# Pairwise bilinear features on one core: eight batch blocks of 128 columns in place of two halves of 512

## The chip, the cores and the metric

One core of a Trainium2 chip runs the whole program in one launch. The metric is device time in microseconds, the median of the runs shown; the profile is one further execution of the same program. The engines are called PE (TensorE matmul), PEld (its weight loads), DVE (VectorE), ACT (ScalarE), POOL (GpSimd) and SP (SyncE), as in the profile.

## What is computed

```
e[b, f, :] = tbl_f[ids[b, f]]                   # b < 1024, f < 32, 64 numbers each
z[b, f]    = sum_d e[b, f, d]
o[b, p]    = e[b, i_p, :] @ K[p] @ e[b, j_p, :] # the 496 pairs i < j, K[p] is 64x64
h = relu([z, o, dense] @ W_top1 + b1)           # 544 -> 512
h = relu(h @ W_top2 + b2)                       # 512 -> 256
y = h @ W_top3                                  # 256 -> 1
```

All of it is fp32.

## The kernel before

**Gathers.** Two fields make a *pair* m (fields 2m and 2m+1, 128 rows once transposed). POOL gathers by index, 128 batch rows of one field per indirect DMA (L250), so a pair of 512 batch columns takes eight gathers into one of four slots of `x_nat`. PE transposes each 128x128 piece into `xt_ps` (L333), a single PSUM bank, and ACT copies the pair to `x2` (L262). PE may not write the next pair to `xt_ps` before that copy (the wait on `s_x2` at L329). Pairs come in falling order of m, half by half: 32 of them.

**Units.** A unit (a, m) multiplies the fields of pair a with four 64x64 kernel matrices: one matmul uses rows 0 to 63 of the array (L345), the other rows 64 to 127 (L353); they write the two banks of one of three PSUM slots `t_ps`, 512 columns each. Units with m = None pair a field with its neighbour and need a shifted copy of x (`x_other`, L270). fp32 makes of every matmul two passes, so a unit is two passes on either half of the array. DVE multiplies the slot by x_j into one of eight slots `prod` (L307). There are 128 units to a half. PE waits for DVE to free the slot it used three units ago (L343).

**Sums.** A *round* (L368) sums two units' products over the 64 rows of each field, with four matmuls of a 32-column selector into the four column groups of `z_ps`; 16 rounds fill a z tile, which ACT copies to SBUF (L276). *Embedding sums* (L377) do the same to x itself, once per half, in `xt_ps`.

**Order.** PE, ACT and DVE run in the order of one list, `plan`, that build() writes with assumed costs: a pair is due when the clock of the plan passes FIRST + EVERY * (n + 1); otherwise the next unit, if its pairs have been planned; and two rounds whenever four units are ahead of them by more than SUM_LAG. Each engine works its own list strictly in order and waits on semaphores. After the last unit come layer 1 of half 0, the last rounds, layer 1 of half 1, layers 2 and 3 (L399 to L435).

Of the kernel before, what the change touches and what calls it, by code (L numbers as in the profile page):

```python
# [4 lines left out]
PART = 128  # L5
B = 1024
# [7 lines left out]
BT = HB // PART  # L14
ROWS = 32
# [3 lines left out]
def unit_order():  # L19


    order = []
    for a in range(NF - 1, -1, -1):
        order += [(a, m) for m in range(a + 1, NF)]
        if a % 2 == 0:
            order.append((a, None))
    return order


UNIT_LIST = unit_order()  # L30
# [3 lines left out]
ROUNDS = UNITS // A_ROUND  # L34
ROUNDS_A_Z = ROWS // 2
Z_TILES = ROUNDS // ROUNDS_A_Z + 1
# [20 lines left out]
def z_row(t):  # L57

    u, r = t // TILES_A_CHUNK * K_CHUNK + t % K_CHUNK, t % TILES_A_CHUNK // K_CHUNK
    rnd, c = u // A_ROUND, 2 * (u % A_ROUND) + r  # L60
    return rnd // ROUNDS_A_Z, ROWS * c + 2 * (rnd % ROUNDS_A_Z)


def build(nc, ids, tables, kmat, dense_t, w1, b1, w2, b2, w3, out):
# [5 lines left out]
    P_SLOTS = 8  # L70
    X_SLOTS = 4
    O_SLOTS = 2
    N1, N2 = H1 // PART, H2 // PART
    OTHER_LEAD = 4
    SUM_LAG = 2
    SUM_ROUNDS = 2

    with ExitStack() as ctx:
# [7 lines left out]
        x2 = sb("x2", [PART, NF, B])  # L86
# [4 lines left out]
        x_other = sb("x_other", [PART, O_SLOTS, HB])  # L91
        x_nat = sb("x_nat", [PART, X_SLOTS, BT, 2 * D])
# [36 lines left out]

        GATHERED = 16 * 2 * BT  # L130
        PAIRS = HALVES * NF
        ALL_UNITS = HALVES * UNITS
        ALL_ROUNDS = HALVES * ROUNDS
        ALL_INNER = [u for u in range(ALL_UNITS) if UNIT_LIST[u % UNITS][1] is None]

        def unit_of(u):
            return u // UNITS, UNIT_LIST[u % UNITS]
# [4 lines left out]
        def pairs_needed(u):  # L142
            h, (a, _) = unit_of(u)
            return h * NF + NF - a
# [3 lines left out]
        FIRST, EVERY, UNIT, PAIR, ROUND = 12.0, 10.4, 0.95, 0.7, 1.0  # L148
        plan = []
        now, units, rounds, pairs, others = 0.0, 0, 0, 0, 0  # L150
        while units < ALL_UNITS:
            if pairs < PAIRS and now >= FIRST + EVERY * (pairs + 1):
# [3 lines left out]
                if pairs % NF == 0:  # L156
                    plan.append(("embedding sums", pairs // NF - 1))
                    now += 4 * ROUND
            elif pairs_needed(units) <= pairs:
# [7 lines left out]
                if units - SUM_LAG >= A_ROUND * (rounds + SUM_ROUNDS):  # L167
                    for _ in range(SUM_ROUNDS):
                        plan.append(("sum", rounds))
                        rounds += 1  # L170
                        now += ROUND
            else:
                while units >= A_ROUND * (rounds + 1):
                    plan.append(("sum", rounds))
                    rounds += 1
                now = FIRST + EVERY * (pairs + 1)
        plan.append(("layer 1", 0))
        while rounds < ALL_ROUNDS:
            plan.append(("sum", rounds))
            rounds += 1  # L180


        z_order = []
        for what, n in plan:
            if what == "sum" and n % ROUNDS_A_Z == ROUNDS_A_Z - 1:
                z_order.append((n // ROUNDS, n % ROUNDS // ROUNDS_A_Z))
            elif what == "embedding sums":
                z_order.append((n, LAST_Z))

        def z_done(h, zt):  # L190
            return z_order.index((h, zt)) + 1
# [24 lines left out]
        def _(sp):  # L216
# [7 lines left out]
            for h in range(HALVES):  # L224

                sp.wait_ge(s_zout, z_done(h, LAST_Z))
# [8 lines left out]
        def _(pool):  # L235
# [4 lines left out]
            for n in range(PAIRS):  # L240
                h, m = pair_m(n)
# [4 lines left out]
                for r in range(2):  # L246
                    f = 2 * m + r
                    for bt in range(BT):
                        at = (h * BT + bt) * F + f
                        nc.gpsimd.indirect_dma_start(  # L250
                            x_nat[:, slot, bt, D * r:D * r + D], None, tables[f],
# [4 lines left out]
        def _(act):  # L256
            act.dma_start(ids_all[:, :], ids).then_inc(s_ids, 16)
            for what, n in plan:
                if what == "pair":
                    h, m = pair_m(n)  # L260
                    act.wait_ge(s_xt, n + 1)
                    nc.scalar.copy(x2[:, m, cols(h)], xt_ps[:, :]).then_inc(s_x2, 1)  # L262
                elif what == "other":
                    h, (a, _) = unit_of(n)
                    k = ALL_INNER.index(n)
# [4 lines left out]
                    nc.scalar.copy(x_other[D:PART, k % O_SLOTS, :], x2[0:D, a + 1, cols(h)]).then_inc(s_other, 1)  # L270
                elif what == "embedding sums":
                    act.wait_ge(s_xsum, n + 1)
                    nc.scalar.copy(z_sb[:, LAST_Z, cols(n)], xt_ps[:, :]).then_inc(s_zout, 1)
                elif what == "sum" and n % ROUNDS_A_Z == ROUNDS_A_Z - 1:
                    act.wait_ge(s_sum, n + 1)
                    nc.scalar.copy(z_sb[:, n % ROUNDS // ROUNDS_A_Z, cols(n // ROUNDS)], z_ps[:, :])\  # L276
                        .then_inc(s_zout, 1)
# [12 lines left out]
        def _(dve):  # L290
# [5 lines left out]
            for u in range(ALL_UNITS):  # L296
                h, (a, m) = unit_of(u)
                if u >= P_SLOTS:

                    dve.wait_ge(s_sum, (u - P_SLOTS) // A_ROUND + 1)  # L300
                dve.wait_ge(s_t, u + 1)
                if m is None:
                    xj = x2[:, a:a + 2, cols(h)]
                else:
                    xj = x2[:, m:m + 1, cols(h)].broadcast_to([PART, 2, HB])
                view = lambda t: t.rearrange("p (t b) -> p t b", b=HB)
                nc.vector.tensor_tensor(view(prod[:, u % P_SLOTS, :]), view(t_ps[:, u % T_SLOTS, :]), xj,  # L307
                                        ALU.mult).then_inc(s_prod, 1)
# [13 lines left out]
        def _(pe):  # L322
            def pair(n):
                h, m = pair_m(n)
                slot = n % X_SLOTS
                pe.wait_ge(s_gather[slot], GATHERED * (n // X_SLOTS + 1))
                if n > 0:

                    pe.wait_ge(s_x2, n)  # L329
                    if n % NF == 0:  # L330
                        pe.wait_ge(s_zout, z_done(h - 1, LAST_Z))
                for bt in range(BT):
# [3 lines left out]
            def unit(u):  # L336
                h, (a, m) = unit_of(u)
                k = u % UNITS
                if h == 0 and k % K_CHUNK == 0:
                    pe.wait_ge(s_k[k // K_CHUNK], 16)  # L340
                pe.wait_ge(s_x2, pairs_needed(u))
                if u >= T_SLOTS:
                    pe.wait_ge(s_prod, u - T_SLOTS + 1)  # L343
                at = slice(k * PART, k * PART + PART)
                nc.tensor.matmul(t_ps[:, u % T_SLOTS, 0:HB], k_sb[0:D, at], x2[0:D, a, cols(h)],  # L345
                                 start=True, stop=True)
                second = x2[D:PART, a, cols(h)]
                if m is None:

                    n = ALL_INNER.index(u)  # L350
                    pe.wait_ge(s_other, n + 1)
                    second = x_other[D:PART, n % O_SLOTS, :]
                nc.tensor.matmul(t_ps[:, u % T_SLOTS, HB:2 * HB], k_sb[D:PART, at], second,  # L353
                                 start=True, stop=True).then_inc(s_t, 1)
# [4 lines left out]
            def sum_round(g):  # L359
                k = g % ROUNDS_A_Z  # L360
                pe.wait_ge(s_prod, A_ROUND * (g + 1))
                if k == 0 and g > 0:

                    before = g // ROUNDS_A_Z - 1
                    pe.wait_ge(s_zout, z_done(before // LAST_Z, before % LAST_Z))
                for c in range(2 * A_ROUND):
                    u = A_ROUND * g + c // 2
                    last = nc.tensor.matmul(z_ps[ROWS * c:ROWS * c + ROWS, :], selector(k),  # L368
                                            prod[:, u % P_SLOTS, c % 2 * HB:c % 2 * HB + HB],
# [3 lines left out]
            def embedding_sums(h):  # L373
                pe.wait_ge(s_x2, (h + 1) * NF)
                for m in range(NF):
                    k, c = m // 4, m % 4
                    last = nc.tensor.matmul(xt_ps[ROWS * c:ROWS * c + ROWS, :], selector(k), x2[:, m, cols(h)],  # L377
# [3 lines left out]
            def layer_1(h):  # L381

                order = [zt for hb, zt in z_order if hb == h]
# [106 lines left out]
```

## Time and profile before

| | us |
|---|---|
| median of 3 runs (lowest, highest) | 496.08 (495.63, 496.25) |
| the profiled execution: its own time | 495.78 |
| its span, first to last instruction | 494.0 |
| PE busy / DVE / POOL / ACT in the span | 446.4 / 302.0 / 242.4 / 40.0 |

What lies around the span is 495.78 - 494.0 = 1.8 us. In the timeline a row is a merged group of instructions with its start and length; a matmul's length runs past the start of the next one, since matmuls are pipelined, so work on PE is best read from start to start.

### The profile page before, as it was taken

The page shows a single profiled execution, that of the slowest core. Times are in us where ns is not written, and L with a number is a line of the kernel's source. Part 1 is how long each engine was busy: PE and PEld are TensorE (multiplying, and loading weights), DVE is VectorE, ACT ScalarE, POOL GpSimd, SP SyncE. Part 2 cuts the span into 40 slices and gives each one's busy share as a digit, 9 for nine tenths or more (in the row PEclk, how much of TensorE's full clock was granted, in tenths as well). Part 3 has the DMA queues.
Part 4 walks back from the last instruction along what each step waited for, and adds up shares of the span by engine and source line. Part 5 has one row for each costly group of instructions (what it writes and reads, how often), then busy time and mean ns, then how long its engine had stood idle before and what let it go on. Part 6 is the DMA issues. An engine that isn't in the chain of part 4 may idle for free.

```text
span 494.0 us, 5934 instructions
## 1 busy us (share of the span) xinstructions
PE 446.4 (90%) x2360; PEld 155.7 (32%) x2360; DVE 302.0 (61%) x267; ACT 40.0 (8%) x66; POOL 242.4 (49%) x261
## 2 busy tenths in 40 slices
PE   0047788988999999999999999999999999999998
PEld 0012222322333333333333333332333333333442
DVE  0012466666777748777787777775878888851001
ACT  1001000000001000100110001000100000000111
POOL 5777777777777777777777777720000000000000
PEclk9999899999999999999999999999999999999999
DMA  8951111111111111111111111100000000000000
GB/s 323 386 197 27 26 27 28 27 29 27 28 27 28 25 30 28 27 29 28 27 28 26 27 26 29 29 11 4 1 0 1 0 2 0 1 1 0 0 0 0
DMA packets 11452, 19.20 MB, mean 39 GB/s; under 512 B 4865, under 2 KB 4993, under 8 KB 11298
## 3 DMA queue, kind: packets, MB, share of 16 engines
q0 software_dynamic: 8192, 8.40, 7.4%
q1 hardware_dynamic: 3090, 10.30, 5.5%
q8 instruction: 19, 0.31, 0.3%
q10 hardware_dynamic: 144, 0.13, 0.1%
q14 instruction: 7, 0.06, 0.0%
HBM read 18.81 MB, written 0.00 MB: 38 GB/s over the span
## 4 chain that ended last, share of the span: by engine, by line
PE 81%; POOL 9%; issue 5%; DVE 3%; DMA 1%; ACT 0%; DVEq 0%
PE t_ps L345 43%; PE z_ps L368 22%; POOL x_nat L250 9%; PE t_ps L399 5%; PE xt_ps L333 3%; DVE prod L307 2%; PE t_ps L426 2%; PE xt_ps L377 1%; PE t_ps L353 1%; PE xt_ps L399 1%; PE z_ps L399 1%; DMA ids_all<-in_ids 1%; PE t_ps L435 1%; PE xt_ps L426 1%; ACT x L262 0%
## 5 line engine op out<-in xcount | busy, mean ns | idle before, releaser
L307 DVE TENSOR_TENSOR prod<-t_ps,x 128x1024 f32<-128x1024 f32 x256 | 296.5, 1216 | 141.5 <-PE t_ps L353 141.5
L250 POOL DMA_INDIRECT x_nat<-in_tbl,ids_all x256 | 241.9, 945 | 81.1 <-issue 77.7
L345 PE MATMUL t_ps<-x,k_sb 64*128 64x512 f32 x512 | 248.4, 618 | 6.5 <-ACT x L262 3.5
L353 PE MATMUL t_ps<-x,k_sb 64*128 64x512 f32 x480 | 235.2, 620 | 0.0
L345 PEld LDWEIGHTS t_ps<-x,k_sb 64*128 64x128 f32 x512 | 86.9, 189 | 146.4 <-issue 142.6
L368 PE MATMUL z_ps<-prod,select 128*32 128x512 f32 x1024 | 125.2, 602 | 6.7 <-DVE prod L307 6.7
L353 PEld LDWEIGHTS t_ps<-x,k_sb 64*128 64x128 f32 x480 | 81.3, 189 | 0.0
L368 PEld LDWEIGHTS z_ps<-prod,select 128*32 128x32 f32 x1024 | 26.1, 109 | 96.9 <-DVE prod L307 62.0
L333 PE MATMUL xt_ps<-ident,x_nat 128*128 128x128 f32 x128 | 22.4, 300 | 30.5 <-DMA x_nat<-in_tbl,ids_all 30.5
L262 ACT COPY x<-xt_ps 128x512 f32<-128x512 f32 x32 | 18.8, 586 | 268.1 <-PE xt_ps L333 268.1
L333 PEld LDWEIGHTS xt_ps<-ident,x_nat 128*128 128x128 f32 x128 | 14.3, 148 | 55.9 <-issue 40.9
L318 DVE TENSOR_SCALAR k_sb<-t_ps,b_sb 128x512 f32<-128x512 f32 x5 | 3.8, 751 | 37.2 <-PE t_ps L399 24.9
L399 PE MATMUL t_ps<-z_sb,w_sb 128*128 128x512 f32 x60 | 26.2, 594 | 0.0
L353 PE MATMUL t_ps<-x_other,k_sb 64*128 64x512 f32 x32 | 17.7, 635 | 0.0
L276 ACT COPY z_sb<-z_ps 128x512 f32<-128x512 f32 x8 | 4.7, 586 | 144.9 <-PE z_ps L368 144.9
L399 PEld LDWEIGHTS t_ps<-z_sb,w_sb 128*128 128x128 f32 x60 | 11.3, 190 | 14.7 <-issue 14.7
L426 PE MATMUL t_ps<-k_sb,w_sb 128*128 128x512 f32 x24 | 10.5, 592 | 0.0
L270 ACT COPY x_other<-x 64x512 f32<-64x512 f32 x16 | 9.7, 616 | 0.3
L377 PE MATMUL xt_ps<-x,select 128*32 128x512 f32 x64 | 7.3, 595 | 1.4 <-ACT x L262 1.4
L426 PEld LDWEIGHTS t_ps<-k_sb,w_sb 128*128 128x128 f32 x24 | 4.6, 190 | 5.7 <-issue 5.7
L353 PEld LDWEIGHTS t_ps<-x_other,k_sb 64*128 64x128 f32 x32 | 5.6, 195 | 0.0
L318 DVE TENSOR_SCALAR k_sb<-z_ps,b_sb 128x512 f32<-128x512 f32 x1 | 0.8, 751 | 7.8 <-PE z_ps L399 7.8
(24 smaller groups left out, 32.9 us busy)
## 6 DMA issues: line engine op xcount, KB each, us to landing
k_sb<-in_kmat SPq DMA_DIRECT2D x16, 512.0 KB, 10.6
x_nat<-in_tbl,ids_all POOLq DMA_INDIRECT x256, 2.4
w_sb<-in_w SPq DMA_DIRECT2D x1, 1280.0 KB, 15.0
w_sb<-in_w SPq DMA_DIRECT2D x1, 512.0 KB, 15.1
ids_all<-in_ids ACTq DMA_DIRECT2D x1, 128.0 KB, 3.9
z_sb<-in_dense_t SPq DMA_DIRECT2D x2, 32.0 KB, 1.7
b_sb<-in_b SPq DMA_DIRECT2D x1, 2.0 KB, 16.6
b_sb<-in_b SPq DMA_DIRECT2D x1, 1.0 KB, 16.3
```

Source lines behind the costliest of these rows:

```text
L250: nc.gpsimd.indirect_dma_start(x_nat[:, slot, bt, D * r:D * r + D], None, tables[f], bass.IndirectOffsetOnAxis(ap=ids_all[:, at:at + 1], a ...
L262: nc.scalar.copy(x2[:, m, cols(h)], xt_ps[:, :]).then_inc(s_x2, 1)
L270: nc.scalar.copy(x_other[D:PART, k % O_SLOTS, :], x2[0:D, a + 1, cols(h)]).then_inc(s_other, 1)
L307: nc.vector.tensor_tensor(view(prod[:, u % P_SLOTS, :]), view(t_ps[:, u % T_SLOTS, :]), xj, ALU.mult).then_inc(s_prod, 1)
L333: last = nc.tensor.transpose(xt_ps[:, bt * PART:bt * PART + PART], x_nat[:, slot, bt, :], ident[:, :])
L345: nc.tensor.matmul(t_ps[:, u % T_SLOTS, 0:HB], k_sb[0:D, at], x2[0:D, a, cols(h)], start=True, stop=True)
L353: nc.tensor.matmul(t_ps[:, u % T_SLOTS, HB:2 * HB], k_sb[D:PART, at], second, start=True, stop=True).then_inc(s_t, 1)
L368: last = nc.tensor.matmul(z_ps[ROWS * c:ROWS * c + ROWS, :], selector(k), prod[:, u % P_SLOTS, c % 2 * HB:c % 2 * HB + HB], start=(k == 0) ...
L377: last = nc.tensor.matmul(xt_ps[ROWS * c:ROWS * c + ROWS, :], selector(k), x2[:, m, cols(h)], start=(k == 0), stop=(k == NF // 4 - 1))
L399: last = nc.tensor.matmul(bank(q), w1_sb[:, zt, n * PART:n * PART + PART], z_sb[:, zt, cols(h)], start=(zt == order[0]), stop=(zt == order ...
L426: last = nc.tensor.matmul(bank(q), w2_sb[:, k, n * PART:n * PART + PART], h1_sb[:, k, cols(h)], start=(k == 0), stop=(k == N1 - 1))
L435: last = nc.tensor.matmul(bank(q)[0:1, :], w3_sb[:, k:k + 1], h2_sb[:, k, cols(h)], start=(k == 0), stop=(k == N2 - 1))
```

## The change

The batch is cut into eight blocks of W = 128 columns instead of two of 512. Everything that had one item per half now has one per block:

- A pair is 128 columns: two gathers, one transpose, one ACT copy of 128x128. There are 128 pairs. `x_nat` has 16 such slots; `x2` keeps two blocks, so ACT waits before it copies the first pair of block b until all products and the embedding sums of block b-2 are done.
- Four units go together as a *super*: eight matmuls of 128 columns, four to each bank of a slot, each with its own weights. The number of supers over all blocks (8 x 32 = 256), the DVE elements per slot and the matmuls of a round stay as they were. Units are put into supers in the order of a, and sorted by m, so that DVE can take consecutive m in one instruction; a super whose m have no common step takes two (`runs`).
- `prod` has 16 slots; rounds come in batches of 4, 3, 3, 3 and 3 instead of 2. A block has 16 rounds, one generation of `z_ps`, and ACT copies it as four pieces of 128 columns.
- Embedding sums come once per block, with 128 columns. Layers 1 to 3 stay on 512 columns.
- The plan's clock has new figures (FIRST, EVERY, PAIR), pairs are held back until the block before the last is through, and waiting for a pair no longer flushes pending rounds.

```diff
+W = 128
+BLOCKS = B // W
+CHUNKS = W // PART
+SUB = HB // W
+def super_order():
+    order, main, inner = [], [], []
     for a in range(NF - 1, -1, -1):
+        for m in range(a + 1, NF):
+            main.append((a, m))
+            if len(main) == SUB:
+                order.append(sorted(main, key=lambda unit: unit[1]))
+                main = []
         if a % 2 == 0:
-            order.append((a, None))
+            inner.insert(0, (a, None))
+            if len(inner) == SUB:
+                order.append(inner)
+                inner = []
     return order
+S = len(SUPERS)
-ROUNDS = UNITS // A_ROUND
+ROUNDS = S // A_ROUND
+GENS = ROUNDS // ROUNDS_A_Z
+Z_TILES = GENS * SUB + 1
+def runs(ms):
+    found = []
+    for j, m in enumerate(ms):
+        if found:
+            at, first, step, n = found[-1]
+            if n == 1 and m > first or n > 1 and m - first == step * n:
+                found[-1] = (at, first, m - first if n == 1 else step, n + 1)
+                continue
+        found.append((j, m, 1, 1))
+    return found
...
-    P_SLOTS = 8
-    X_SLOTS = 4
+    P_SLOTS = 16
+    X_SLOTS = 16 // CHUNKS
+    X_BLOCKS = 2
-    OTHER_LEAD = 4
-    SUM_LAG = 2
-    SUM_ROUNDS = 2
+    OTHER_LEAD = 3
+    SUM_LAG = 3
+    SUM_BATCHES = [4, 3, 3, 3, 3]
-        x2 = sb("x2", [PART, NF, B])
+        x2 = sb("x2", [PART, X_BLOCKS, NF, W])
-        FIRST, EVERY, UNIT, PAIR, ROUND = 12.0, 10.4, 0.95, 0.7, 1.0
+        FIRST, EVERY, UNIT, PAIR, ROUND = 8.0, 2.55 * CHUNKS, 0.95, 0.2 * CHUNKS, 1.0
-            if pairs < PAIRS and now >= FIRST + EVERY * (pairs + 1):
+            if pairs < PAIRS and now >= FIRST + EVERY * (pairs + 1) and units >= (pairs // NF - 1) * S:
-                if units - SUM_LAG >= A_ROUND * (rounds + SUM_ROUNDS):
+                if units - SUM_LAG >= A_ROUND * (rounds + SUM_BATCHES[batches % len(SUM_BATCHES)]):
             else:
-                while units >= A_ROUND * (rounds + 1):
-                    plan.append(("sum", rounds))
-                    rounds += 1
-                now = FIRST + EVERY * (pairs + 1)
+                now = max(now, FIRST + EVERY * (pairs + 1))
...
                 if what == "pair":
+                    b, m = pair_m(n)
+                    if b >= X_BLOCKS:
+                        act.wait_ge(s_prod, (b - X_BLOCKS + 1) * S)
+                        act.wait_ge(s_xsum, b - X_BLOCKS + 1)
                     act.wait_ge(s_xt, n + 1)
-                    nc.scalar.copy(x2[:, m, cols(h)], xt_ps[:, :]).then_inc(s_x2, 1)
+                    nc.scalar.copy(x2_of(b)[:, m, :], xt_ps[:, 0:W]).then_inc(s_x2, 1)
...
+                    for at, m, step, n in runs([m for _, m in units]):
+                        xj = x2_of(b)[:, m:m + step * (n - 1) + 1:step, :].unsqueeze(1).broadcast_to([PART, 2, n, W])
+                        last = nc.vector.tensor_tensor(dst[:, :, at:at + n, :], src[:, :, at:at + n, :], xj, ALU.mult)
+                    last.then_inc(s_prod, 1)
...
-                for bt in range(BT):
-                    last = nc.tensor.transpose(xt_ps[:, bt * PART:bt * PART + PART], x_nat[:, slot, bt, :], ident[:, :])
+                for c in range(CHUNKS):
+                    last = nc.tensor.transpose(xt_ps[:, c * PART:c * PART + PART], x_nat[:, slot, c, :], ident[:, :])
...
+                for j, (a, m) in enumerate(units):
+                    k = s % S * SUB + j
+                    at = slice(k * PART, k * PART + PART)
+                    second = x2_of(b)[D:PART, a, :] if m is not None else x_other[D:PART, n % O_SLOTS, j, :]
+                    nc.tensor.matmul(t_ps[:, s % T_SLOTS, j * W:j * W + W], k_sb[0:D, at], x2_of(b)[0:D, a, :],
+                                     start=True, stop=True)
+                    last = nc.tensor.matmul(t_ps[:, s % T_SLOTS, HB + j * W:HB + j * W + W], k_sb[D:PART, at], second,
+                                            start=True, stop=True)
+                last.then_inc(s_t, 1)
```

## Rows read from the trace of the kernel before

**Rows 1.** Windows: length, busy time (count) of each engine, granted clock, DMA share, GB/s

```profile
0.00:19.40 19.40, 0.00 (x0) 0.03 (x1) 0.36 (x4) 1.28 (x1) 11.62 (x17) 1.00 0.91 345
19.40:36.50 17.10, 5.98 (x16) 2.67 (x16) 2.33 (x2) 1.79 (x3) 12.83 (x15) 1.00 0.72 260
36.50:101.00 64.50, 53.51 (x273) 17.61 (x273) 34.89 (x31) 5.37 (x9) 48.87 (x52) 0.97 0.12 27
101.00:437.60 336.60, 332.96 (x1940) 113.27 (x1936) 257.54 (x223) 26.52 (x45) 169.03 (x179) 1.00 0.08 19
437.60:494.00 56.40, 53.94 (x138) 22.12 (x136) 6.90 (x9) 5.08 (x8) 0.00 (x0) 1.00 0.00 0
```

**Rows 2.** Timeline of the start: start, length, engine, line, operation, count, idle before

```profile
19.40 1.09 PE L333 MATMUL xt_ps<-ident,x_nat 128*128 128x128 f32 x4 [19.40 <-DMA x_nat<-in_tbl,ids_all]
...
29.69 1.11 PE L333 MATMUL xt_ps<-ident,x_nat 128*128 128x128 f32 x4 [9.21 <-DMA x_nat<-in_tbl,ids_all]
...
31.58 1.19 PE L345 MATMUL t_ps<-x,k_sb 64*128 64x512 f32 x1 [0.77 <-ACT x L262]
```

**Rows 3.** Groups by line: busy us, mean ns, idle before and what ended it

```profile
L307 DVE TENSOR_TENSOR prod<-t_ps,x 128x1024 f32<-128x1024 f32 x256 | 296.5, 1216 | 141.5 <-PE t_ps L353 141.5
...
L250 POOL DMA_INDIRECT x_nat<-in_tbl,ids_all x256 | 241.9, 945 | 81.1 <-issue 77.7 <-DMA ids_all<-in_ids 3.4
```

**Rows 4.** Timeline of a late period: two rounds, four units, the next rounds

```profile
361.96 1.92 PE L368 MATMUL z_ps<-prod,select 128*32 128x512 f32 x16
...
363.81 0.69 PE L345 MATMUL t_ps<-x,k_sb 64*128 64x512 f32 x1
...
364.35 0.59 PE L345 MATMUL t_ps<-x,k_sb 64*128 64x512 f32 x1
...
364.78 0.59 PE L345 MATMUL t_ps<-x,k_sb 64*128 64x512 f32 x1
...
365.06 3.49 DVE L307 TENSOR_TENSOR prod<-t_ps,x 128x1024 f32<-128x1024 f32 x3 [0.92 <-PE t_ps L353]
...
365.63 0.59 PE L345 MATMUL t_ps<-x,k_sb 64*128 64x512 f32 x1
...
366.40 0.18 PEld L345 LDWEIGHTS t_ps<-x,k_sb 64*128 64x128 f32 x1 [0.57 <-issue]
366.44 0.18 PEld L353 LDWEIGHTS t_ps<-x,k_sb 64*128 64x128 f32 x1
...
366.51 0.19 PEld L345 LDWEIGHTS t_ps<-x,k_sb 64*128 64x128 f32 x1
366.54 0.19 PEld L353 LDWEIGHTS t_ps<-x,k_sb 64*128 64x128 f32 x1
...
367.49 1.07 PE L368 MATMUL z_ps<-prod,select 128*32 128x512 f32 x8
```

**Rows 5.** Timeline in two narrow windows: the last three, then two, of four transposes

```profile
307.22 0.49 PE L333 MATMUL xt_ps<-ident,x_nat 128*128 128x128 f32 x3
...
307.33 0.38 PE L333 MATMUL xt_ps<-ident,x_nat 128*128 128x128 f32 x2
```

**Rows 6.** Timeline of a pair between two units

```profile
126.17 0.59 PE L345 MATMUL t_ps<-x,k_sb 64*128 64x512 f32 x1
...
127.12 0.66 PE L333 MATMUL xt_ps<-ident,x_nat 128*128 128x128 f32 x4
...
127.71 0.69 PE L345 MATMUL t_ps<-x,k_sb 64*128 64x512 f32 x1
```

**Rows 7.** Timeline of a pair, its copy, and work that waits for the copy

```profile
177.69 0.66 PE L333 MATMUL xt_ps<-ident,x_nat 128*128 128x128 f32 x4
178.38 0.59 ACT L262 COPY x<-xt_ps 128x512 f32<-128x512 f32 x1 [10.16 <-PE xt_ps L333]
...
179.02 1.50 PE L377 MATMUL xt_ps<-x,select 128*32 128x512 f32 x12 [0.68 <-ACT x L262]
```

**Rows 8.** Chain of waits: from a gather's issue to its landing

```profile
63.74 2.36 DMA x_nat<-in_tbl,ids_all
```

More of the change, by code:

```diff
@@ L128, in build, with x2_of, pairs_needed @@
         s_out = sem("out_stored")
[L130 to L137, printed above, removed]
+        GATHERED = 16 * 2 * CHUNKS
+        PAIRS = BLOCKS * NF
+        ALL_S = BLOCKS * S
+        ALL_ROUNDS = BLOCKS * ROUNDS
+        ALL_INNER = [s for s in range(ALL_S) if SUPERS[s % S][0][1] is None]
         def pair_m(n):
             return n // NF, NF - 1 - n % NF
-        def pairs_needed(u):
-            h, (a, _) = unit_of(u)
-            return h * NF + NF - a
-        FIRST, EVERY, UNIT, PAIR, ROUND = 12.0, 10.4, 0.95, 0.7, 1.0
+        def x2_of(b):
+            return x2[:, b % X_BLOCKS]
+        def pairs_needed(s):
+            return s // S * NF + NF - min(a for a, _ in SUPERS[s % S])
+        FIRST, EVERY, UNIT, PAIR, ROUND = 8.0, 2.55 * CHUNKS, 0.95, 0.2 * CHUNKS, 1.0
         plan = []
-        now, units, rounds, pairs, others = 0.0, 0, 0, 0, 0
-        while units < ALL_UNITS:
-            if pairs < PAIRS and now >= FIRST + EVERY * (pairs + 1):
+        now, units, rounds, pairs, others, batches = 0.0, 0, 0, 0, 0, 0
+        while units < ALL_S:
+            if pairs < PAIRS and now >= FIRST + EVERY * (pairs + 1) and units >= (pairs // NF - 1) * S:
                 plan.append(("pair", pairs))
@@ L166, in build @@
                 now += UNIT
[L167 to L168 removed]
+                if units - SUM_LAG >= A_ROUND * (rounds + SUM_BATCHES[batches % len(SUM_BATCHES)]):
+                    for _ in range(SUM_BATCHES[batches % len(SUM_BATCHES)]):
                         plan.append(("sum", rounds))
@@ L330, in pair @@
                     if n % NF == 0:
-                        pe.wait_ge(s_zout, z_done(h - 1, LAST_Z))
-                for bt in range(BT):
-                    last = nc.tensor.transpose(xt_ps[:, bt * PART:bt * PART + PART], x_nat[:, slot, bt, :], ident[:, :])
+                        pe.wait_ge(s_zout, z_done(b - 1, None))
+                for c in range(CHUNKS):
+                    last = nc.tensor.transpose(xt_ps[:, c * PART:c * PART + PART], x_nat[:, slot, c, :], ident[:, :])
                 last.then_inc(s_xt, 1)
[L336 to L350, printed above, removed]
-                    pe.wait_ge(s_other, n + 1)
-                    second = x_other[D:PART, n % O_SLOTS, :]
-                nc.tensor.matmul(t_ps[:, u % T_SLOTS, HB:2 * HB], k_sb[D:PART, at], second,
-                                 start=True, stop=True).then_inc(s_t, 1)
@@ new lines, in unit @@
+            def unit(s):
+                b, units = s // S, SUPERS[s % S]
+                if b == 0:
+                    for c in range(K_CHUNKS):
+                        if s * SUB <= c * K_CHUNK < s * SUB + SUB:
+                            pe.wait_ge(s_k[c], 16)
+                pe.wait_ge(s_x2, pairs_needed(s))
+                if s >= T_SLOTS:
+                    pe.wait_ge(s_prod, s - T_SLOTS + 1)
+                if units[0][1] is None:
+                    n = ALL_INNER.index(s)
+                    pe.wait_ge(s_other, n + 1)
+                for j, (a, m) in enumerate(units):
[7 more added lines that the diff above has]
+                last.then_inc(s_t, 1)
@@ L381, in layer_1 @@
             def layer_1(h):
-                order = [zt for hb, zt in z_order if hb == h]
+                order = []
+                for gen in sorted([*range(GENS), None], key=lambda gen: z_done_half(h, gen)):
+                    order += [(LAST_Z, None)] if gen is None else [(gen * SUB + j, gen) for j in range(SUB)]
                 for n in range(N1):
```

99 lines of the change are left out of this document (52 added, 47 removed).

## The prediction

> **What bounds the kernel now.** I read first the windows of five stages [rows 1]. Up to 19.4 us PE does nothing, to 36.5 us it is busy 6.0 of 17.1 us, to 101 us 53.5 of 64.5; from there to 437.6 us it is busy 333.0 of 336.6, and the layers take the last 56.4. So the long middle belongs to PE and the start to something else. The timeline of the start names it [rows 2]: the first pair waits for its DMA until 19.40, the second until 29.69, and the first unit starts at 31.58. Behind them stands POOL: by the groups by line 256 gathers keep it for 241.9 us, with 77.7 us of issue between them [rows 3], so one gather takes (241.9 + 77.7) / 256 = 1.25 us, a pair of eight 10 us, all of them 320 us. DVE takes 1.216 us to a unit and has idle time in the middle (257.5 of 336.6 busy), POOL is ahead. The reader should see two different kernels: one that starves until about 100 us, and one where every PE microsecond counts.
>
> What PE pays in the middle is read from start to start [rows 4]. A pass is 0.43 us (364.35 to 364.78), a unit 0.86; the first unit behind rounds 0.97 (363.81 to 364.78), so a run of units costs 0.11 to enter; a unit that hands over to a round or a pair costs 0.09 to 0.10 more (0.95 from 126.17 to 127.12 in [rows 6]). Two rounds take 1.85 (361.96 to 363.81): 0.88 for the first, 0.97 with the hand-over for the second.
>
> **Units.** A super streams the same columns as a unit, but in sixteen passes of 128, eight on either half of the array, each with a fresh 128-column weight load. What such a pass costs the trace shows for the transposes, which load 128 columns and stream 128: they start 0.11 us apart (307.22, 307.33) [rows 5]; to the nanosecond the spacing is 109, and four in 0.59 and one step more or less agree. That the two halves load at once is in [rows 4]: the loads of L345 and L353 start at 366.40 and 366.44, their next ones at 366.51 and 366.54, each 0.11 behind its own half's and not behind the other's. So I take 8 x 0.109 = 0.872 for 0.86: +0.01 a unit, nothing gained. The lower end is the same (no pass can be shorter than its 128 columns at the rate of the 512, 0.43 / 4 = 0.107). The upper end is a load that is not hidden, 0.18 to 0.19 us a pass as these rows have it.
>
> The Trainium skill (TensorE: Matmul & The Clock Gate, section Back-to-back issue gap) says that a stream of load and matmul is set by both, and gives for bf16 about 81 ns at 128 columns, sustained, where the isolated gap is about 56. By that ratio a pass would be an estimated 0.159 us and the whole an estimated 98 us longer than by the row; it speaks against this change, and the four transposes do not show it.
>
> **Pairs.** They go from 32 to 128. A pair of four transposes took 0.59 (127.12 to 127.71) [rows 6]; three steps of 0.11 fewer leave 0.26 for one. Between two units it also costs the hand-over 0.09 and the new entry 0.11: 0.46 us for 0.11 us of work. Worse is a pair right behind a pair. PE waits for the copy out of the one bank: transposes at 177.69, copy at 178.38, waiting work at 179.02, 1.33 us [rows 7]. With one transpose that is 1.00, and the copy shrinks from 0.59 to something between 0.15 (a quarter) and 0.59 (no gain). DVE's 3.49 us for three [rows 4] are 1.14 a step against 1.216 alone, so some 0.1 us of a single instruction does not scale; I take 0.27, hence 0.68 from pair to pair, with ends of 0.56 and 1.00.
>
> **The new order.** I wrote the plan out with its new constants. Pairs are held back until the block before the last is through, and then come in heaps: nine in a row behind unit 159, fourteen behind unit 191; 46 times a pair follows a pair. From pair 9 on there are 246 units in 91 runs; 86 rounds followed by a round and 39 by something else; 68 pairs before a unit, 51 before a pair or the embedding sums; 8 embedding sums (eight passes and a hand-over, 1.0 each). The sum: 246 x 0.872 = 214.5; entries 91 x 0.11 = 10.0; hand-overs 91 x 0.095 = 8.7; rounds 86 x 0.88 + 39 x 0.97 = 113.5; pairs 68 x 0.26 + 51 x 0.68 = 52.4; embedding sums 8.0. Together 407 us. The same count over the old order gives 330 of the 336.6 us of the fourth window [rows 1]; the rest there are waits.
>
> **The start.** A pair now takes two gathers, 2.5 us. Pair 3 ends with the eighth gather and pair 7 with the sixteenth, the very gathers that let PE start at 19.40 and 29.69 [rows 2]. Four pairs make the first super, so units start at about 20 us instead of 31.6, and at half speed: early passes show 1.19 us for 0.59 although the granted clock reads 1.00, the upper of its two levels (2.4 GHz). Units 5 to 9 behind pair 7, at up to 1.8 us each, put pair 9 at 36.5 (bounds 34 and 39). From there gathers are ahead: later ones land 2.36 us from issue [rows 8], so pair n is there at about 7.4 + 1.25 (2n + 1) us or a few later while the weights load (DMA share 0.91 and 0.72 [rows 1]), and PE uses 1.6 us a unit. The last are in by 328 us.
>
> **Waits.** Three slots of t_ps stay. DVE starts 0.28 us behind a unit's stream (last pass of 0.43 from 364.35, DVE at 365.06), steps by 1.14, and a slot is streamed into again 0.23 behind its product (366.27, load at 366.40). In a run of six units without a pair the fifth could start at 3.49 but its slot is free at 0.87 + 0.28 + 1.14 + 1.21 + 0.23 = 3.73, and the sixth loses 0.27 more. There are 13 such runs (0.5 us each) and two of eight (1.0 each); ten extra DVE instructions in a block of 32 supers, 0.08 each, add perhaps 1.5: together 10 us, between 4 and 20. Elsewhere pairs hide it, and if they went it would cost that 0.5 a run again.
>
> ACT's new wait stands before the first copy of blocks 2 to 7; queued behind it are the next copies, and PE's next pair waits for them. Before pairs 80, 96 and 112 three units have just gone, whose last product is ready 0.87 + 0.28 + 2 x 1.14 + 1.21 = 4.64 us behind their start, the transpose at 3.0: 1.6 each, 0.6 at pair 64, 5.5 together (2 to 8). POOL is held by 16 slots, some 40 us ahead; nothing waits for it.
>
> **Tail.** Layers as before, 56.4, plus one more round behind layer 1 of half 0, 0.9.
>
> **Sum.** 36.5 + 407.3 + 10 + 5.5 + 57.3 = 516.6 us of span; with 1.8 us around it 518.4, against 495.78 for the profiled execution, which stands 0.3 under the median. I say 518.5. In words: some 19 us of starving saved at the start, 8 us by fewer batches of rounds, 45 to 50 lost to pairs.
>
> **Rivals.** *Exposed weight loads*: passes at 0.186 instead of 0.109 cost 8 x 0.077 x 246 = 152 us, so 670, half of it 595. For it: never before here did both halves load and stream without a pause. Against: [rows 4, 5]. By the ratio of the Trainium skill's page above (TensorE: Matmul & The Clock Gate) it would be an estimated 617.
>
> *Pairs are cheap* (the other side): my sum charges 119 pairs 52.4 + 51 x 0.095 + 68 x 0.11 = 64.7 us, 0.54 each. If PE neither drains around a single transpose nor feels the copy, and a pair costs the 0.2 that the plan assumes, 41 us go: 478. It decides from 0.35 a pair down, where the time is 496. For it: the work is 0.11 us. Against: the gaps of [rows 6, 7] are there with full-size pairs.
>
> *Starts as late as before* (the change does not do what it says): with the gathers' landing stretched further by the weights, or the slow early passes lasting, pair 9 comes at 50: 532.
>
> *DVE becomes the bound*: PE leaves it 407 / 246 = 1.65 us a super; products cut into pieces of 128 would have to take 1.6 instead of 1.22: 530 to 570.
>
> **Numbers.** Forecast 0.66, its own range 503 to 535 from the bounds above (start, copy, slots, ACT's wait); exposed loads 0.10; late start or DVE 0.09; cheap pairs 0.15, of which 0.11 ends faster and 0.04 within 0.2%, about what a measurement here can tell from no change. So slower 0.85. The range that leaves out 2 in 10 runs from 498, the top of the cheap-pair case, to 560.
>
> **What would show it.** Right: units 0.87 apart in a run; 0.26 from a transpose to a unit, near 0.7 from transpose to transpose; PE nearly always busy or in those gaps from 36 us on; the first unit near 20 us; PE waiting on ACT's copy (L333 on the line of the copy) for some 25 to 40 us, which the old waits do not have. Wrong: passes of L345 farther apart than 0.11; a single transpose under 0.2; layer 1 starting before 437 us.

## The result, and the profile after

The changed kernel takes 541.0 us (median of 4 runs, 538.70 to 541.47) against 496.16 (4 runs, 495.63 to 497.22): a ratio of 1.089 [1.086, 1.093], slower by 45 us where 22 were forecast. Below, a unit of the changed kernel is a super of the section on the change: sixteen passes. The profiled execution is the quickest of the four, 538.7 with a span of 536.9; the other three show a granted clock of 0.968 where it shows 0.975.

Windows of the changed kernel, cut at the first transpose, at pair 9, at 101 us and at layer 1, as in [rows 1] (busy time and count of PE, PEld, DVE, ACT and POOL, then the granted clock, the DMA share and GB/s):

```profile
0.00:19.40 19.40, 1.66 (x4) 0.73 (x4) 0.36 (x4) 2.08 (x4) 11.90 (x17) 1.00 0.92 346
19.40:38.80 19.40, 17.04 (x166) 14.45 (x165) 10.61 (x13) 2.21 (x7) 14.52 (x17) 1.00 0.65 233
38.80:101.00 62.20, 59.04 (x770) 40.09 (x771) 40.62 (x45) 8.11 (x27) 47.08 (x50) 1.00 0.13 28
101.00:479.70 378.70, 349.50 (x4556) 248.27 (x4544) 247.90 (x278) 38.25 (x122) 169.36 (x179) 0.96 0.08 18
479.70:536.90 57.20, 54.78 (x146) 22.37 (x144) 7.09 (x9) 5.08 (x8) 0.00 (x0) 1.00 0.00 0
```

The start is no longer starved (PE busy 17.0 of the second 19.4 us). The layers take 57.2 where they took 56.4. All of the loss is in the long middle, and it is more than the 42 us by which that window grew: at 101 us the changed kernel has started 43 units and 20 rounds and the kernel before 32 and 16, some 13 us of work (11 x 0.89 + 4 x 0.87). PE had 3.6 us without work there in [rows 1], and now has 378.7 - 349.5 = 29.2, besides 16.5 us more of busy time. The granted clock of this stage is 0.96, no longer 1.00.

The start in the timeline, to set against [rows 2]:

```profile
19.14 0.48 PE L378 MATMUL xt_ps<-ident,x_nat 128*128 128x128 f32 x1 [2.00 <-DMA x_nat<-in_tbl,ids_all]
...
20.07 0.55 PE L398 MATMUL t_ps<-x,k_sb 64*128 64x128 f32 x1 [0.45 <-ACT x L301]
```

The first unit comes at 20.07 instead of 31.58. A unit late in the run, against [rows 4] (each pass of a half is one row):

```profile
403.47 0.37 PE L398 MATMUL t_ps<-x,k_sb 64*128 64x128 f32 x1
...
403.69 0.27 PE L398 MATMUL t_ps<-x,k_sb 64*128 64x128 f32 x1
403.69 0.19 PEld L398 LDWEIGHTS t_ps<-x,k_sb 64*128 64x128 f32 x1
...
403.80 0.27 PE L398 MATMUL t_ps<-x,k_sb 64*128 64x128 f32 x1
403.80 0.19 PEld L398 LDWEIGHTS t_ps<-x,k_sb 64*128 64x128 f32 x1
...
404.58 0.27 PE L398 MATMUL t_ps<-x,k_sb 64*128 64x128 f32 x1
```

Loads of 0.19 lie beside passes that start 0.11 apart: (404.58 - 403.69) / 8 = 0.111. A unit costs 0.89 start to start. The next timeline is the heap of pairs behind unit 127, where pairs follow each other:

```profile
249.75 0.30 PE L378 MATMUL xt_ps<-ident,x_nat 128*128 128x128 f32 x1 [0.52 <-ACT x L301]
...
250.16 0.27 ACT L301 COPY x<-xt_ps 128x128 f32<-128x128 f32 x1 [0.56 <-PE xt_ps L378]
...
250.57 0.30 PE L378 MATMUL xt_ps<-ident,x_nat 128*128 128x128 f32 x1 [0.52 <-ACT x L301]
```

Transpose and copy take turns: 0.82 from pair to pair for 0.11 us of PE's work, 0.52 of it waiting for ACT. Then the clock. These windows pair the stretch ahead of each fall of the clock with the stretch behind it:

```profile
246.60:251.70 5.10, 1.53 (x9) 0.76 (x7) 1.88 (x2) 1.06 (x4) 3.33 (x4) 1.00 0.07 17
251.80:255.20 3.40, 3.40 (x29) 2.95 (x31) 1.29 (x2) 0.53 (x2) 2.48 (x4) 0.50 0.10 24
305.30:309.70 4.40, 1.18 (x6) 0.50 (x4) 1.84 (x2) 0.85 (x4) 2.84 (x3) 1.00 0.06 15
309.80:320.00 10.20, 7.85 (x52) 6.16 (x54) 2.38 (x3) 1.71 (x7) 7.69 (x9) 0.50 0.11 26
367.60:371.20 3.60, 0.86 (x3) 0.34 (x3) 1.81 (x2) 0.64 (x3) 0.00 (x0) 1.00 0.00 0
371.20:384.90 13.70, 8.16 (x41) 5.33 (x43) 1.13 (x2) 3.09 (x12) 0.00 (x0) 0.50 0.00 1
```

Each of three heaps begins with PE busy for a quarter to a third of the time; then TensorE runs at the lower level (1.2 GHz) for 3.4, 10.2 and 13.7 us. In the timeline of the last two stretches the step from pair to pair grows to 0.97 and a pass of a unit to 0.21:

```profile
314.68 0.42 PE L398 MATMUL t_ps<-x,k_sb 64*128 64x128 f32 x1
314.89 0.42 PE L398 MATMUL t_ps<-x,k_sb 64*128 64x128 f32 x1
...
375.38 0.45 PE L378 MATMUL xt_ps<-ident,x_nat 128*128 128x128 f32 x1 [0.52 <-ACT x L301]
...
376.35 0.45 PE L378 MATMUL xt_ps<-ident,x_nat 128*128 128x128 f32 x1 [0.52 <-ACT x L301]
```

The waits of the changed kernel (us in total, times, longest), with the two that the prediction had named:

```profile
ACT x L301 <- DVE prod L348: 67.1, 4, 30.1
...
PE xt_ps L378 <- ACT x L301: 28.5, 44, 2.0
```

The first is ACT before the first copy of blocks 4 to 7. Its 67 us are mostly idle time that costs nothing; what PE loses by it is part of the second row, the 28.5 us that PE waits at the transposes for ACT's copies: three of these 44 waits, those at blocks 5 to 7, are 2.0 each.

### The profile page after: what moved, and what is told of

It reads as the page before. It is cut to its first block, busy times and chain, and to the rows that moved or that the text cites. A ratio compares the mean times of both kernels' runs of the same rounds, so it can differ in the third digit from the quotient of the medians.

```text
span 536.9 us, 12828 instructions
## 1 busy us (share of the span) xinstructions
PE 482.0 (90%) x5624; PEld 325.9 (61%) x5624; DVE 306.6 (57%) x347; ACT 55.7 (10%) x168; POOL 242.9 (45%) x261
## 4 chain that ended last, share of the span: by engine, by line
PE 88%; ACT 3%; issue 3%; DVE 2%; DMA 2%; POOL 1%; ACTq 0%; DVEq 0%
PE t_ps L398 44%; PE z_ps L416 22%; PE xt_ps L378 7%; PE t_ps L449 5%; PE t_ps L400 5%; ACT x L301 3%; PE t_ps L476 2%; PE xt_ps L425 2%; POOL x_nat L285 1%; DMA x_nat<-in_tbl,ids_all 1%; DVE prod L352 1%; DVE prod L348 1%; PE xt_ps L449 1%; PE z_ps L449 1%; DMA ids_all<-in_ids 1%
## 5 line engine op out<-in xcount | busy, mean ns | idle before, releaser
L352 DVE TENSOR_TENSOR prod<-t_ps,x 128x1024 f32<-128x1024 f32 (+3 forms) x320 | 283.8, 950 | 179.2 <-PE t_ps L400 178.3
L398 PE MATMUL t_ps<-x,k_sb 64*128 64x128 f32 x2048 | 271.9, 285 | 2.9 <-ACT x L301 2.0
L398 PEld LDWEIGHTS t_ps<-x,k_sb 64*128 64x128 f32 x2048 | 247.4, 194 | 31.9 <-issue 18.6
L400 PE MATMUL t_ps<-x,k_sb 64*128 64x128 f32 x1920 | 258.4, 286 | 0.0
L400 PEld LDWEIGHTS t_ps<-x,k_sb 64*128 64x128 f32 x1920 | 233.5, 194 | 0.0
L416 PE MATMUL z_ps<-prod,select 128*32 128x512 f32 x1024 | 118.2, 596 | 0.0
L378 PE MATMUL xt_ps<-ident,x_nat 128*128 128x128 f32 x128 | 44.5, 348 | 46.2 <-ACT x L301 28.5
L301 ACT COPY x<-xt_ps 128x128 f32<-128x128 f32 x128 | 34.1, 266 | 301.0 <-PE xt_ps L378 233.9
L416 PEld LDWEIGHTS z_ps<-prod,select 128*32 128x32 f32 x1024 | 29.2, 109 | 58.2 <-issue 46.3
L348 DVE TENSOR_TENSOR prod<-t_ps,x 128x1024 f32<-128x1024 f32 x16 | 19.4, 1216 | 0.1
L400 PE MATMUL t_ps<-x_other,k_sb 64*128 64x128 f32 x128 | 17.2, 274 | 0.0
L400 PEld LDWEIGHTS t_ps<-x_other,k_sb 64*128 64x128 f32 x128 | 15.5, 188 | 0.0
L425 PE MATMUL xt_ps<-x,select 128*32 128x128 f32 x256 | 8.7, 276 | 3.3 <-ACT x L301 3.3
```

The costliest lines, as they stand in the source:

```text
L301: nc.scalar.copy(x2_of(b)[:, m, :], xt_ps[:, 0:W]).then_inc(s_x2, 1)
L348: nc.vector.tensor_tensor(dst, src, xj, ALU.mult).then_inc(s_prod, 1)
L352: last = nc.vector.tensor_tensor(dst[:, :, at:at + n, :], src[:, :, at:at + n, :], xj, ALU.mult)
L378: last = nc.tensor.transpose(xt_ps[:, c * PART:c * PART + PART], x_nat[:, slot, c, :], ident[:, :])
L398: nc.tensor.matmul(t_ps[:, s % T_SLOTS, j * W:j * W + W], k_sb[0:D, at], x2_of(b)[0:D, a, :], start=True, stop=True)
L400: last = nc.tensor.matmul(t_ps[:, s % T_SLOTS, HB + j * W:HB + j * W + W], k_sb[D:PART, at], second, start=True, stop=True)
```

## The experiments

The theory: the loss is that of 128 single pairs, each a change of form for PE (a form is how the array is divided: whole for a transpose, two halves of 64 rows for a unit, four groups of 32 columns for a round), and above all of those that stand behind a pair. Rivals: the weight loads are not hidden; the half clock makes up the loss; the rounds in batches of three and four. Times are medians; ratios are to the kernel before, measured beside each, with their intervals.

**Weight loads: the kernel before, each unit cut into passes of 128 columns.**

```diff
+                for j in range(0, HB, PART):
+                    nc.tensor.matmul(t_ps[:, u % T_SLOTS, j:j + PART], k_sb[0:D, at], first[:, j:j + PART], ...)
+                    last = nc.tensor.matmul(t_ps[:, u % T_SLOTS, HB + j:HB + j + PART], k_sb[D:PART, at],
+                                            second[:, j:j + PART], ...)
```

> The kernel before, with one part of the change alone: each unit's two matmuls of 512 columns are cut into four of 128 with the same weights, so PE works its units in sixteen short passes as the changed kernel does; pairs, blocks and order stay. If the short passes cost what the changed kernel's rows show (0.893 us a unit in a run, against 0.859), 256 units give 8.7 us: 505. If they are worth the 0.013 a unit of the prediction: 499.5. If the units carry most of the 45 us that the change lost: 530 or more.

Measured 503.31 (501.65 to 504.39), 1.013 [1.009, 1.017]. In its timeline, ten passes from 363.76 to 364.88 take 1.12:

```profile
363.76 0.27 PE L353 MATMUL t_ps<-x,k_sb 64*128 64x128 f32 x1
...
364.88 0.27 PE L353 MATMUL t_ps<-x,k_sb 64*128 64x128 f32 x1
```

Every pass has its own weight load, 0.19 us long, and the loads stay hidden. So the short passes cost 7 of the 45 us, and exposed loads are out as the cause.

**Heaps: no pair right behind a pair, if the next unit can go** (46 steps from pair to pair become 3).

```diff
+            free = pairs_needed(units) <= pairs
+            behind = plan and plan[-1][0] in ("pair", "embedding sums")
-            if pairs < PAIRS and ... and units >= (pairs // NF - 1) * S:
+            if pairs < PAIRS and ... and units >= (pairs // NF - 1) * S and not (behind and free):
```

> The changed kernel, with one line of the order's rule more: a pair is not planned right behind another pair (or behind embedding sums) while a unit can go. 46 places where a pair follows a pair become 3; the number of pairs, units and rounds is the same. Theory 'heaps': a pair behind a pair costs 0.8 to 1.0 us of waiting for the copy, one between units 0.46, and the granted clock no longer falls to half in the heaps: 43.3 us of such steps become some 20, and the units behind the heaps save some 7: 510. Rival 'many small pairs wherever they stand': the time stays within 5 us of 541, since each pair still changes the tile form and back.

Measured 511.1 (510.47 to 512.89), 1.028 [1.024, 1.033]: 30 us of the 45 are the heaps, the half clock in them included. The granted clock is 1.00 in all four runs. The wait that was 28.5 us is gone (the lines of the code have moved by three):

```profile
PE xt_ps L381 <- ACT x L304: 3.4, 4, 0.9
```

**The same by depth: x kept for four blocks**, so that pairs need not be held back.

```diff
-    X_BLOCKS = 2
+    X_BLOCKS = 4
-            ... units >= (pairs // NF - 1) * S:
+            ... units >= (pairs // NF - X_BLOCKS + 1) * S:
```

> The changed kernel with one size changed: x kept for four blocks instead of two, and the rule that holds pairs back loosened to match, so no heap of nine or fourteen pairs forms (25 places where a pair follows a pair instead of 46, none longer than three) and ACT's wait for old products is not met. By the steps of the profile, 21 of them at 0.95 us become 0.46, some 5 us of ACT's wait and 8 us of half clock go: 518. If the hold for two blocks costs nothing by itself: 535 to 541.

Measured 513.93 (513.55 to 516.46), 1.035 [1.030, 1.039]; 25 steps from pair to pair are left, and the clock is 1.00. Two ways that share nothing but fewer heaps end within 3 us of each other.

**The clock alone, first attempt: a quarter of the next unit between two pairs of a heap.** The first (a, m) of the next unit is computed one or more extra times into the slot where that unit overwrites it.

```diff
+                    if after == "pair" and ahead >= S and pairs_needed(ahead) <= n and ...:
+                        part(ahead)
```

> The changed kernel with its heaps of pairs as they are, but where a pair follows a pair PE also works a quarter of the next unit (eight of its 32 instructions, done again later with the unit), 0.42 us that fit into the 0.5 us of waiting for the copy. Nothing is left out. Theory 'clock': the half clock in the heaps (27 us of the profile) comes from PE doing a tenth of its work there; with the filler it stays up, pairs in the heaps come 0.8 instead of 0.97 us apart and the units behind them run at full speed: some 12 us less, 529. Rival 'the copy's chain alone': 541, or a few us more if the filler gets in the way.

Measured 542.06 (538.16 to 544.66), 1.091 [1.083, 1.098]: a miss. The clock fell all the same in two heaps, behind these stretches, in which PE was busy for more than two thirds of the time:

```profile
247.00:252.70 5.70, 3.92 (x48) 2.95 (x44) 3.48 (x3) 0.80 (x3) 2.61 (x3) 1.00 0.06 12
366.00:372.20 6.20, 4.42 (x50) 3.17 (x46) 3.43 (x3) 1.06 (x4) 0.00 (x0) 1.00 0.00 0
```

There the filler made each step longer (timeline):

```profile
372.34 0.45 PE L378 MATMUL xt_ps<-ident,x_nat 128*128 128x128 f32 x1
...
373.45 0.47 PE L378 MATMUL xt_ps<-ident,x_nat 128*128 128x128 f32 x1
```

1.11 instead of 0.97; every quarter unit changes PE's form twice. So this run does not price the clock, and what it shows speaks against idle time alone as the reason for the fall.

**The clock alone, second attempt: filler of the transpose's own form.** Four matmuls of the identity by itself behind each pair that a pair follows, from block 1 on.

```diff
+            def fill(s):
+                pe.wait_ge(s_prod, s - T_SLOTS + 1)
+                for _ in range(4):
+                    nc.tensor.matmul(t_ps[:, s % T_SLOTS, 0:PART], ident[:, :], ident[:, :], start=True, stop=True)
```

> The changed kernel with four more matmuls (identity by identity, 128 columns, of the same full-array form as the transpose, so with no change of form) behind every pair that another pair follows from block 1 on; their results go into a slot that the next unit overwrites, so the output is the reference's. PE waits 0.52 us of each 0.82 for ACT's copy there; four passes of 0.11 fill that time. Theory (a PE that is idle most of a heap falls to half clock): granted clock 1.00 in all heaps, pairs in heaps 0.82 apart, the units behind them at 0.9 to 1.0, about 8 us gone: 533. Rival (the clock falls for another reason, or these matmuls don't hold it): three stretches at 0.50 as before, pairs at 0.97 there and the time at 541 or a little above. Second rival (the cold stretches cost little): clock 1.00 and still 539 or more. Should four passes delay the next transpose, pairs lie farther apart than 0.82 with the clock at 1.00.

Measured 536.89 (536.59 to 538.46), 1.080 [1.078, 1.083], the clock 1.00 in all five runs. The filler was longer than expected: four fp32 matmuls are eight passes, 1.06 us, so pairs stand 1.00 apart (timeline):

```profile
373.69 0.27 PE L378 MATMUL xt_ps<-ident,x_nat 128*128 128x128 f32 x1
...
373.80 1.06 PE L407 MATMUL t_ps<-ident 128*128 128x128 f32 x8
...
374.69 0.27 PE L378 MATMUL xt_ps<-ident,x_nat 128*128 128x128 f32 x1
```

The windows of the three heaps with the units behind them show the upper level throughout:

```profile
246.60:256.00 9.40, 8.29 (x99) 7.01 (x90) 3.84 (x4) 1.06 (x4) 3.78 (x4) 1.00 0.05 10
305.30:320.00 14.70, 13.59 (x158) 12.90 (x156) 4.48 (x5) 2.66 (x10) 8.50 (x9) 1.00 0.11 19
367.60:385.00 17.40, 16.29 (x170) 15.84 (x168) 3.42 (x4) 3.73 (x14) 0.00 (x0) 1.00 0.00 1
```

Over the 41 steps from pair to pair from pair 25 on this kernel takes 46.0 us and the changed one 41.8, of which 2.0 are the half clock in 14 of them (0.97 instead of 0.82). Against steps at the upper level the filler thus adds 46.0 - 41.8 + 2.0 = 6.2 us, and yet the kernel is 4.1 us quicker than the changed one. The half clock therefore cost 4.1 + 6.2 = 10.3 us by the medians. The two profiled executions give 2.25 us less between pairs 9 and 127, hence 8.5. Either way the clock is about a fifth of the loss.

**Fewer steps: blocks of 128, pairs transposed and copied four at a time from block 1 on** (44 steps instead of 128, also spread).

```diff
+        for b in range(BLOCKS):
+            for size in ([1] * NF if b == 0 else [4] * (NF // 4)):
+                LOADS.append((b * NF + at, size))
...
-                    nc.scalar.copy(x2_of(b)[:, m, :], xt_ps[:, 0:W])
+                    nc.scalar.copy(x2_of(b)[:, m:m + size, :], xt_ps[:, 0:size * W].rearrange(...))
```

> The changed kernel with the pairs of blocks 1 to 7 taken four at a time (four transposes into the four quarters of the bank, one copy of 128x512; block 0 still one by one), and spread as in e_spread. 128 pair steps become 44. If the pairs are what the change lost: 112 steps of 0.46 become 28 of 0.79, 29 us under e_spread, less some 8 for more runs of six units that wait for DVE's slots: 489, faster than before. If the loss lies in the units, the slots or the start: 505 or more.

Measured 494.63 (494.11 to 497.06), 0.996 [0.994, 0.998]. The 45 us are gone with the small steps, units of 128-column passes and all. It missed by 5.6. Leave out the first step of every run of units, which carries the change of form: the other 143 steps from unit to unit are 1.00 in the mean where 0.89 is the floor, 15 us of waits for a slot that DVE has not freed.

**Blocks of 256** (64 pairs of two transposes).

```diff
-W = 128
+W = 256
```

> The changed kernel with one size changed: blocks of 256 columns (four of them, two units to a slot, pairs of two transposes, 64 pairs, passes of 256 columns). By the pairs theory 64 steps of 0.57 us, two of them behind a pair, and units of 0.865 give some 384 us of PE work; with 35 us of starving at the start, 10 of slots and the tail: 487. If the loss is in the short passes or the longer batches of rounds rather than the pairs: over 505.

Measured 486.73 (486.32 to 486.88), 0.979 [0.975, 0.983].

**Blocks of 256, two pairs a step from block 1 on** (40 steps), with the edit of the four-at-a-time kernel.

> e_w256 with pairs spread and taken two at a time from block 1 on (again four transposes and one copy of 128x512): 64 steps of 0.57 us become 16 of 0.57 and 24 of 0.79. By the price of a step, 8 us less than e_w256: 479. If pairs at this number no longer matter: 487.

Measured 489.39 (489.12 to 490.05), 0.985 [0.981, 0.988]: fewer steps made it slower than the kernel with single pairs, where 479 was expected. Its timeline, in a run of six units that starts at 334.42 behind the embedding sums:

```profile
337.76 0.38 PE L418 MATMUL t_ps<-x,k_sb 64*128 64x256 f32 x1
338.17 0.45 PE L418 MATMUL t_ps<-x,k_sb 64*128 64x256 f32 x1
338.46 0.38 PE L418 MATMUL t_ps<-x,k_sb 64*128 64x256 f32 x1
...
338.89 0.38 PE L418 MATMUL t_ps<-x,k_sb 64*128 64x256 f32 x1
339.30 0.45 PE L418 MATMUL t_ps<-x,k_sb 64*128 64x256 f32 x1
```

Passes lie 0.22 apart, but 0.41 from 337.76 to 338.17 and again from 338.89 to 339.30: the fifth and the sixth unit wait for their slots. Counted as before, 160 steps from unit to unit are 0.991 in the mean instead of 0.863 (20 us); with single pairs there were 118, of 0.946 (10 us). The pairs had been giving DVE time to catch up.

**Rounds in batches of two again.** The same two lines in four kernels:

```diff
-    SUM_LAG = 3
-    SUM_BATCHES = [4, 3, 3, 3, 3]
+    SUM_LAG = 2
+    SUM_BATCHES = [2] * 8
```

In the changed kernel:

> The changed kernel with the rounds in batches of two as before (64 instead of 40), nothing else. The slot waits of the runs of six and eight, 10 us in its profile, go; 24 more changes of form cost 7; some waits of the heaps move: 538, hardly below 541. If batches of three and four pay by themselves: 548.

Measured 534.19 (533.35 to 535.31), 1.074 [1.071, 1.078]. In the four-at-a-time kernel:

> e_quad with the rounds in batches of two again (64 batches instead of 40, runs of four units instead of six). By the slot waits of the prediction (0.5 us in a run of six, 1.0 in one of eight, none in one of four) some 14 us go, and 24 more changes between units and rounds at 0.3 cost 7: 487.5. If longer batches pay, as few changes would have it: 502.

Measured 485.09 (484.35 to 486.41), 0.976 [0.972, 0.980]. In blocks of 256:

> e_w256 (blocks of 256, pairs one by one) with the rounds in batches of two. 9.8 us of slot waits in its profile go, 24 more changes cost 7: 484. Against e_w256_two_b2, which has no slot waits either, this prices the pair steps alone: 64 instead of 40, by the step 8 us more, 488. If a pair step costs nothing when DVE has no backlog: 480.

Measured 482.23 (481.59 to 482.58), 0.969 [0.966, 0.972]. In blocks of 256 with two pairs a step:

> e_w256_two with the rounds in batches of two. Slot waits of runs of six go (some 13 us), 24 more changes of form cost 7: 473. If longer batches pay: 486.

Measured 479.86 (479.58 to 480.02), 0.965 [0.962, 0.969], the quickest of all and 3.5% under the kernel before. Batches of two gain 6.8, 9.5, 4.5 and 9.5 us in this order, most in the two kernels with the fewest pair steps (44 and 40). The slot waits are gone in all four: counted as before, a unit follows a unit after 0.893 in both kernels with blocks of 128, and after 0.873 and 0.867 in those of 256.

The last kernel missed its 473 by 7. Against the one before it, 24 fewer pair steps are worth 2.4 us and not the 8 of the price for a pair between two units: of the 48 pairs of blocks 1 to 3 in the kernel with single pairs, 23 stand between a round and a unit, where a hand-over is due anyway (0.97 from a round's start to a pair as well as to a unit).

Windows of the last kernel, cut at the first unit, 101 us and layer 1:

```profile
25.40:101.00 75.60, 70.50 (x578) 43.08 (x580) 49.80 (x43) 8.03 (x19) 57.10 (x61) 1.00 0.21 53
101.00:421.40 320.40, 314.97 (x2732) 192.15 (x2728) 245.53 (x213) 26.11 (x45) 168.95 (x179) 1.00 0.11 20
```

Units start at 25.4 instead of 31.6, and layer 1 at 421.4 instead of 437.6.

## Why the prediction was right in kind and short in size

The forecast of the likeliest case held in kind: slower, by the pairs, with units nearly as cheap as before and an earlier start that does not pay for them. It fell short by 22.5 us, and 541 lies outside that case's own range (503 to 535). The wide range (498 to 560) holds it only because it also covered a late start and a bound by DVE, of which neither came. Its terms, as the profiled execution has them:

| term | forecast | measured |
|---|---|---|
| first unit | about 20 | 20.07 |
| pair 9 starts | 36.5 | 38.85 |
| unit behind unit in a run, no wait | 0.872 | 0.893 |
| pair before a unit | 0.26 | 0.258 |
| pair to pair, full clock | 0.68 | 0.82 |
| 51 steps from a pair to a pair or the embedding sums, ACT's wait | 51 x 0.68 + 5.5 = 40.2 | 49.1 |
| units at half clock | none | 5.8 |
| tail | 57.3 | 57.2 |

The span is 20.3 us over the forecast 516.6. The terms give 2.35 for the start, 246 x 0.021 = 5.2 for the units, 8.9 for the pairs (2.0 of it the half clock) and 5.8 for the units at half clock, 22.2 together; the 1.9 too much lies in small terms of either sign, among them DVE's slots: 7.2 us of waits between units, where 10 were forecast.

*Units.* The weighing of the four transposes of [rows 5] against a ratio from the Trainium skill (TensorE: Matmul & The Clock Gate, Back-to-back issue gap) came out for the rows: a pass takes 0.111, not 0.159, and the kernel with cut passes is 7 us slower, not 98. What the four transposes were too few to show is the last 0.0026 us a pass, which comes eight times in each of 246 units.

*Pair to pair* is the step that was mis-sized. The copy was right (0.27 forecast, 0.266 measured), and so was where PE waits (25 to 40 us forecast on ACT's copy, 28.5 measured at the transposes and 3.3 at the embedding sums). What was short is the hand-over: between the transpose's end and ACT's start lie 0.11 us, between the copy's end and the next transpose 0.14 (250.05 to 250.16, 250.43 to 250.57), where [rows 7] had 0.03 and 0.05. I had scaled the copy and kept the old hand-overs.

The first is longer by a part of the change that the prediction priced only at the first pair of a block: from block 2 on, two waits (for old products and old embedding sums) stand before every copy, and they cost time though long met. Where ACT was not busy with something else, it starts 0.04 us behind the transpose up to pair 31 and 0.11 from pair 32 on, in every kernel that keeps x for two blocks; with four blocks the step comes at pair 64, where the waits begin. Here is pair 50, first in the changed kernel, with ACT's semaphore instruction ahead of the copy (three in the 7 us around it, of 38 ns), then with four blocks, where there is none:

```profile
155.63 0.33 PE L378 MATMUL xt_ps<-ident,x_nat 128*128 128x128 f32 x1
156.08 0.27 ACT L301 COPY x<-xt_ps 128x128 f32<-128x128 f32 x1 [5.55 <-PE xt_ps L378]
...
L300 ACTq EVENT_SEMAPHORE  x3: 38/38/38, 150.2 to 156.8; - x3
...
155.28 0.33 PE L378 MATMUL xt_ps<-ident,x_nat 128*128 128x128 f32 x1
155.65 0.27 ACT L301 COPY x<-xt_ps 128x128 f32<-128x128 f32 x1 [5.55 <-PE xt_ps L378]
```

The second was read from a row of another kind: what waits for the copy in [rows 7] are embedding sums, not a pair. These start 0.05 behind their copy in the changed kernel too (8 of 8), and a transpose 0.14 (44 of 44):

```profile
233.60 0.27 ACT L301 COPY x<-xt_ps 128x128 f32<-128x128 f32 x1 [0.56 <-PE xt_ps L378]
233.92 0.54 PE L425 MATMUL xt_ps<-x,select 128*32 128x128 f32 x12 [0.43 <-ACT x L301]
```

Together 0.08 + 0.09, less 0.03 for a transpose that is 0.30 long and not 0.33, make the 0.14 that were missing. At the 35 to 40 places where PE waited for such a copy the two waits made some 3 us. Why a transpose starts later than the sums stays open; a pair has a wait for its gathers besides the one for the copy.

*The clock* was left out altogether: the prediction put pairs in heaps of nine and fourteen and PE's idle time in them at most of each step, and did not ask what becomes of its clock there. The kernel before had shown one such fall, the 0.97 of [rows 1], behind waits of PE for DVE and for a gather:

```profile
52.30:57.40 5.10, 1.75 (x16) 0.57 (x12) 1.12 (x1) 0.54 (x1) 3.77 (x4) 1.00 0.12 26
57.40:60.80 3.40, 3.25 (x8) 1.63 (x10) 1.06 (x1) 0.05 (x1) 2.69 (x3) 0.50 0.13 31
```

Row by row it cost some 8 us of the profiled execution: 14 steps at 0.97 instead of 0.82 (2.0), and the way from the first unit behind each heap to the fourth, 8.9, 9.9 and 9.9 us where the kernel with filler takes 7.3, 7.3 and 8.4 (5.8 together). The kernel with filler gives 8.5 to 10.3.

*ACT's wait* before the first pair of a block was forecast at 1.6 for blocks 5 to 7; those first steps take 2.33 instead of 0.82, so 1.5. That was right.

*Batches of rounds* were credited with 8 us by fewer entries, and the waits for slots charged with 10. Undoing the batches gains 6.8 us: the net was a loss more than three times the 2 us in the sum. As the slot waits in the trace are 7.2 us, little of the 8 of credit can have come. The warning in the same paragraph, that pairs hide these waits and that they come back when the pairs go, is what the kernel with two pairs a step showed.

*Rivals.* Exposed loads: out, by the cut passes. Cheap pairs: out, since 0.82 at a pair and 0.26 plus an entry at a unit were paid. Late start: 2.35 us of it. DVE as the bound: out for the whole, since PE waits for ACT and not for DVE in the heaps; it bounds only runs of more than four units, for 7 us in the changed kernel and 10 to 20 in those with fewer pair steps.

## What to carry to other kernels

A step that hands one PSUM bank between two engines has a fixed price, here 0.82 us for 0.11 us of PE's work: cut the tile smaller and the price is paid more often, so batch small steps into one hand-over, and put other work between two of them. Read that price from a row with the same two neighbours, and count the semaphore waits on the way: two that were long met made up 0.08 of the 0.82. (Putting them before the first copy of a block alone was not run.) Before the batch of another stage is enlarged, look at what stands between the units of a run: three slots last for four units, and a pair or two rounds in between were what let DVE catch up. The win was in the same change at another size: blocks of 256 with rounds in twos keep the earlier start and leave out the loss.

## What the runs showed of the hardware that was not expected

A heap of single transposes with ACT's copies between them took TensorE from its upper to its lower level of clock, three times in one run, after stretches in which PE was busy 1.53 of 5.10, 1.18 of 4.40 and 0.86 of 3.60 us; with full-array matmuls filling the gaps the clock stayed at 1.00 in five of five runs. A quarter unit as filler held it in one heap of three and lost it in two, behind 3.92 of 5.70 and 4.42 of 6.20 us busy. What in these stretches lowers it, idle time or the kind of work, the runs do not tell apart.

Two semaphore waits that have long been met, before an ACT copy, put its start 0.08 us later (0.113 instead of 0.037 behind the transpose, in all the kernels cut into blocks).

A single transpose of 0.11 us between two units costs 0.46, as forecast: 0.10 more for the unit before it, 0.26 from its start to the next unit's, 0.10 more for that unit. Loading 128 columns of weights for a pass of 128 columns on both halves at once, without a pause, cost 4% over passes of 512: 0.111 a pass where a quarter of 0.43 is 0.107.
